# Last expert stage: where TensorE turns the second half's routing weights, and which engine makes one low part

**Profiler page.** The page is one execution under the profiler, slowest core; times in us unless marked ns, Lnnn a source line. Parts: engine busy times, 40 slices in busy tenths (PEclk is TensorE's granted clock), DMA queues, the critical chain, the costliest instruction groups (busy, mean ns, idle before and its releaser), DMA issues.

```text
span 605.0 us, 15657 instructions; the slowest of 8 cores (602.6 to 605.0 us)
## 1 busy us (share of the span) xinstructions
PE 585.5 (97%) x5649; PEld 367.4 (61%) x5649; DVE 454.9 (75%) x1113; ACT 457.4 (76%) x1323; POOL 307.6 (51%) x466
## 2 busy tenths in 40 slices
PE   8999989999999999889999999999999999999996
PEld 6543233453333356457777777778777777777985
DVE  4989989988888867786667666675777776777476
ACT  4999989999999977466776767765757666767744
POOL 2522256434551100157666577886576776764343
PEclk9999989999999999999999999999999999999999
DMA  6058421010000000000000100100000000000000
GB/s 187 30 134 223 121 56 29 1 31 1 1 2 2 2 2 1 1 2 2 1 2 2 41 2 2 36 3 1 3 1 7 19 19 8 1 1 3 1 2 18
DMA packets 19572, 15.09 MB, mean 25 GB/s; under 512 B 8052, under 2 KB 17015, under 8 KB 19368
## 3 DMA queue, kind: packets, MB, share of 16 engines
q1 hardware_dynamic: 19496, 14.09, 9.1%
HBM read 10.67 MB, written 0.26 MB: 18 GB/s over the span
## 4 chain that ended last, share of the span: by engine, by line
PE 53%; DVE 3%; issue 1%; POOL 1%; ACT 0%; POOLq 0%; DVEq 0%; ACTq 0%
PE a_bank L2096 16%; PE a_bank L2081 15%; PE a_score L2134 12%; PE a_bank L2067 5%; DVE a_e L2426 2%; PE a_bank L2074 1%; PE a_score L1631 1%; PE a_bank L2061 1%; PE a_bank L2048 1%; PE a_score L2048 1%; POOL v L1606 1%; PE a_score L1677 0%; DVE v L2391 0%; ACT v L1728 0%; DVE v L1761 0%
## 5 line engine op out<-in xcount | busy, mean ns | idle before, releaser
L972 ACT ACTIVATE a_e<-a_score,a_neg_max 128x256 f32<-128x256 f32 (+1 forms) x416 | 190.1, 506 | 8.5 <-DVE a_neg_max L1080 7.0
L2426 DVE TENSOR_SCALAR_CACHE_REDUCE a_e<-a_score,mask_fill 128x577 f32<-128x577 f32 (+1 forms) x128 | 133.7, 1046 | 59.9 <-PE a_score L2134 59.7
L1080 DVE TENSOR_REDUCE a_neg_max<-a_score 128x2 f32<-128x512 f32 (+1 forms) x208 | 132.6, 679 | 18.0 <-PE a_score L807 17.3
L2354 POOL TENSOR_SCALAR a_e<-a_e,a_recip 128x1601 f32<-128x1601 f32 x64 | 102.0, 1604 | 78.6 <-DVE a_recip L2438 78.6
L2217 ACT ACTIVATE a_e<-a_e,a_least 128x1601 f32<-128x1601 f32 x64 | 103.4, 1620 | 2.3 <-DVE a_least L2433 2.3
L2081 PE MATMUL a_bank<-ident,a_e 128*128 128x128 f32 (+1 forms) x832 | 99.6, 275 | 1.5 <-DVE cwT L2398 0.8
L2210 ACT ACTIVATE a_eT<-a_bank 128x512 f32<-128x512 f32 (+1 forms) x160 | 77.5, 537 | 29.4 <-PE a_bank L2081 29.4
L972 ACT ACTIVATION_READ_ACCUMULATOR a_e<-a_score,a_neg_max 128x1 f32 (+1 forms) x416 | 99.2, 238 | 0.0
L2096 PEld LDWEIGHTS a_bank<-a_eT,v 128*64 128x64 f32 (+1 forms) x1664 | 90.2, 137 | 13.0 <-issue 12.7
L2096 PE MATMUL a_bank<-a_eT,v 128*64 128x128 f32 (+1 forms) x1664 | 98.0, 275 | 0.0
L2081 PEld LDWEIGHTS a_bank<-ident,a_e 128*128 128x128 f32 (+1 forms) x832 | 90.6, 141 | 7.3 <-DVE v L2391 1.3
(11 more groups left out here) (292 smaller groups left out, 690.0 us busy)
## 6 DMA issues: line engine op xcount, KB each, us to landing
a_k_op<-a_k_parts SPq DMA_DIRECT2D x28, 100.1 KB, 2.2
v<-in_mask_BxSxS_ik SPq DMA_DIRECT2D x3, 512.0 KB, 7.5
v<-in_mask_BxSxS_ik SPq DMA_DIRECT2D x1, 1089.0 KB, 12.3
v<-in_ctx SPq DMA_DIRECT2D x2, 512.0 KB
a_wkv_in<-in_L_xattn_Wkv SPq DMA_DIRECT2D x1, 1024.0 KB, 14.6
v<-in_mask_BxSxS_ik SPq DMA_DIRECT2D x1, 577.0 KB, 10.2
v<-in_ctx SPq DMA_DIRECT2D x2, 256.0 KB, 4.4
a_wq_in<-in_L_xattn_Wq SPq DMA_DIRECT2D x1, 512.0 KB
```

Source lines behind the costliest of these rows:

```text
L972: ex = nc.scalar.activation(e[n % SLOTS][0:r, i, :], score[w % SCORES][0:r, i % 2, :], ACT.Exp, bias=neg_max[n % SLOTS][0:r, i:i + 1], acc ...
L1080: nc.vector.tensor_reduce(neg_max[n % SLOTS][0:r, w % 2 * 2:w % 2 * 2 + 2], score[w % SCORES][0:r, :, :], AX.X, ALU.max, negate=True).then ...
L2354: nc.gpsimd.tensor_scalar(x, x, recip[u % SLOTS][:, 0:1], 1.0, ALU.mult, ALU.mult).then_inc(s_norm, 1)
L2426: nc.vector.tensor_scalar(e[u % SLOTS][:, w], taken(i, half), sh.mask_fill[:, b * QT + q:b * QT + q + 1], None, ALU.add, ALU.min, accum_ou ...
```

**Timings so far.**

| what | value |
| --- | --- |
| time, median of 3 runs | 607.54 us (607.26 to 609.8) |
| profiled execution, its own time | 607.14 us |
| its span on the slowest core | 605.0 us |
| spans of the 8 cores | 602.6 to 605.0 us, granted TensorE clock 0.996 to 0.999 |
| TensorE busy in the span | 585.5 us (97%) |
| VectorE, ScalarE, GpSimd busy | 454.9, 457.4, 307.6 us |
| TensorE waits for the routing weights (line 1653) | 1.0 us, once |
| low parts on GpSimd from 580 us on (line 1606) | 0.667 to 0.672 us each |
| low parts of items 16 and 17 on VectorE (line 1775) | 0.91 us for both |

**Reference program.**

```python
shared = jax.nn.silu(xf @ Sg) * (xf @ Su) @ Sd
probs = jax.nn.softmax(xf @ Wr, axis=-1)
topk_p, topk_i = jax.lax.top_k(probs, K)          # K = 2 of 16
cw = jnp.zeros((T, n_exp), x.dtype).at[jnp.arange(T)[:, None], topk_i].add(topk_p)
...
y = jax.nn.silu(xf @ wg) * (xf @ wu) @ wd
return (acc + y * c[:, None], None)
...
return (routed + shared).reshape(b, s, d)
```

**Modification.** WEIGHTS_AT goes from 8 to 9, and the turn moves on TensorE: before, it stood behind the down product of item 7 and ahead of the gate and up product of item 11. Now it stands behind the gate and up product of item 11 and the down product of item 8, and just ahead of the spread of item 10. VectorE copies the turned weights at the same place in its order as before. The low part of item 3 goes from GpSimd, where it stood behind the root, to VectorE, where it stands behind the product of item 4 and ahead of item 4's multiplication by its weights.

```diff
-    TURNED_AT, ROUTER_AT, WEIGHTS_AT = 4, 5, 8
+    TURNED_AT, ROUTER_AT, WEIGHTS_AT = 4, 5, 9
@@ def gpsimd(pool)
                 nc.gpsimd.tensor_tensor(rstd[:, :], rstd[:, :], sh.minus_half[:, 0:HT], ALU.pow).then_inc(s_root, 1)
+                pool.wait_ge(s_lo, i + 1)
+                continue
 
             pool.wait_ge(s_hi, i + 1)
@@ def next_item(i), TensorE
             if i + AHEAD < ITEMS:
                 gate_up(i + AHEAD)
-            if i + 1 < ITEMS and place(i + 1)[1]:
+            if i == WEIGHTS_AT:
+                down(i - 1)
+                turn_weights()
                 spread(i + 1)
-            down(i - 1)
+            else:
+                if i + 1 < ITEMS and place(i + 1)[1]:
+                    spread(i + 1)
+                down(i - 1)
@@ def rest(), TensorE
                 if i == ROUTER_AT:
                     router()
-                if i == WEIGHTS_AT:
-                    turn_weights()
@@ def rest(), VectorE
             for i in range(3, ITEMS):
                 next_item(i)
+                if i == TURNED_AT - 1:
+                    low(i)
                 if i == TURNED_AT:
                     normalise()
...
-                if i == WEIGHTS_AT + 1:
+                if i == WEIGHTS_AT:
                     weights_out()
```

**Estimate beforehand.** The prediction took TensorE to bound the stage, apart from a few waits. Its terms, +0.7 us for the turn and -0.4 us for the low part, summed to +0.3 us: 607.8 us, range 606.7 to 608.9.

**After the run.** The kernel needs nearly the same time, 0.21% more.

The changed kernel takes 609.36 us, the median of 17 runs (608.47 to 611.28), against 608.26 us for the kernel before in as many runs, the three known ahead of the prediction among them. The ratio is 1.0021, 95% interval 1.0013 to 1.0029: 1.3 us slower. The median of before is 0.7 us above that of those three runs alone (607.54 us). Runs in which one die was disturbed are left out of every ratio.

The account below looks back on a forecast made before the run.

Parts of the forecast that it names:

- The low part on VectorE: Beside the normalised rows: GpSimd freed, second turn of the rows up to 0.6 us earlier; 0.4 us taken, carried to the weights.
- The turn behind the down product: Around the turn of the routing weights: the product of item 12 starts at 593.45 instead of 592.71, costing 0.7 us.
- the filled wait: TensorE's wait of 0.96 us at the weights' turn, to be filled with the gate and up product of item 11.
- Behind it nothing is left that gives it back: After the product of item 12: the 0.7 us loss stays, as TensorE sets the pace to the end.
- The way named for a slower end: Second row instruction caught by GpSimd, turn held up in full, items 4 and 5 delayed: 608.6 us; slower by over 0.5%: 0.03.

**Why the prediction was right or wrong.**

The prediction was +0.3 us, 607.8 us, and it was wrong: the kernel became 1.3 us slower (ratio 1.0021, 1.0013 to 1.0029), and 609.36 us lies above the range given. Of the distance from 607.8 to 609.36 us, 0.7 us is the base: the forecast started from 607.54 us, the median of three runs, and 17 runs of the same kernel gave 608.26 us. The rest is the change itself: +1.1 us by the medians and +1.3 us by the ratio, where +0.3 us was forecast. Counted from 608.26 us the top of the range would have been 609.6 us, so what shows the miss is the size of the change and its cause, more than the place of 609.36 us.

**The main cause** is the clock of TensorE, a term that the sum did not have. Behind three waits of 1.01, 0.35 and 0.41 us, with only 0.74 us of work in the 2.51 us from 591.15 to 593.66 (the kernel before had 1.28 us in as long a stretch from the start of its wait), the granted clock fell from 2.4 to 1.2 GHz on seven of the eight cores of the profiled execution, and the rest of the stage, 9.61 us from the gate and up product of item 12 to the end of the last down product, took 10.99 to 11.26 us there: 1.4 to 1.65 us more for the same work. With eight unused products put into the 1.01 us wait and all else the same, the clock stayed at 1.00 on all cores, the stretch took 9.62 us again, and the kernel took 608.34 us against 608.23 us for the one before (ratio 0.9999, 0.9989 to 1.0009). On TensorE's clock the Trainium skill ("TensorE: Matmul & The Clock Gate", "The HAM clock gate") says that the throttled state is the default and that activity releases it. The run with the unused products agrees: with TensorE busy in that wait the clock stayed at 1.00 on all eight cores.

**The low part on VectorE: right.** The prediction read two row instructions that took 1.44 us beside GpSimd's low parts as held up by them, and took 0.4 us of gain, with 0.6 us if both got through ahead of GpSimd's next low part. The pair took 0.59 us in the profile after, and both instructions got through. With this part alone the stage ended 0.50 us earlier on seven of eight cores, the kernel at 607.42 us against 608.23 us. On the eighth core of the kernel before the second row instruction had got through anyway, in 0.33 us, while GpSimd's low part beside it took 0.78 in place of 0.67 us, and that core's stage already ended 0.50 us ahead of the others. The Trainium skill ("SBUF — State Buffer", "SBUF: two separate sides") describes a pair of ports that VectorE, in some kinds of its instructions, shares with GpSimd, and that one of the two holds for a whole instruction. By that rule a pair without GpSimd beside it runs free, and the trace agrees: 1.44 us became 0.59 us. Not every overlap costs time, though: the low part on VectorE took 0.43 us in the middle of GpSimd's root instruction, no more than the 0.45 us of each of the last two low parts, as far as GpSimd's spans, which are rough, can show an overlap. That it is the ports and nothing else that the row instructions wait for was not tested.

**The turn behind the down product: right in its waits, and incomplete.** The prediction said that the filled wait would come back as a wait for GpSimd's low part and one for the copy, and that the product of item 12 would start 0.7 us later. With the turn moved alone it started 0.73 to 0.79 us later, and where the clock held, the stage ended 0.74 us later. It missed that the wait was not filled but moved: TensorE took the product of item 11 at once and then waited 1.01 us for the high half of item 8. VectorE multiplies item 8 by its weights from 591.23 us on, right behind the last instruction of the routing at 591.12, so the down product of item 8 and the turn wait for the same work.

**The step that failed** is the last one of that term, "Behind it nothing is left that gives it back, since TensorE sets the pace to the end", and with it the sum: a term for the clock was put at nothing. The pace of TensorE was taken as fixed. At the turn the trace of before shows a granted clock of 1.00 with 0.96 us of idle in a row, and nothing in the sum asked whether 1.77 us of idle within 2.51 us would leave it there. The same trace held a warning: at about 77 us, behind a wait of 2.0 us that all eight cores have, the clock fell on five of them. The low part and the order give -0.50 + 0.74 = +0.24 us, which is what the traces show at item 12, close to the +0.3 us predicted. The other 1.1 us or so are the clock's: the ratio is 1.0021 with the change and 0.9999 with the change and the wait filled, and the mean span of a core is 605.99 and 604.88 us.

The way named for a slower end, at 608.6 us or 1.1 us above the base, began with a second row instruction caught by GpSimd. That did not happen on any core of the profiled execution: the slower end came from the clock, which no way named.

**What to carry to other kernels.**

Moving a wait is not the same as filling it. Before a change puts several short waits of TensorE close together, add up its idle time over the few microseconds around them and compare with stretches of the same trace in which the granted clock held; where it falls, all work behind pays until it is back. Look through the whole trace for such falls before the forecast, and on every core: a core that kept its clock says nothing about the next one. When a stretch slows with every instruction in it longer, look at the granted clock by core before looking for contention. Two parts of a change are best timed apart: here one gained 0.50 us and the other lost over 2 us on most cores.

**What the runs showed of the hardware that was not expected.**

- Waits of at most 1.01 us each were enough to bring the clock down: on seven of eight cores with both parts, on six of eight with the turn alone, each in one profiled execution. Before, with 0.96 us and 0.26 us and more work between them, no core of the profiled execution fell at that place.
- Cores with the same waits did not behave alike: core 6 kept its clock and ended its stage 1.4 to 1.7 us ahead of the others. In the kernel before, behind the same wait of 2.0 us at about 77 us, five cores fell and three did not. What makes one core fall and another not was not tested.
- Filling only the longest of the three waits was enough. How little work would do was not tried.
